# VectorE makes w and v first in a quad, scans behind q and c11, and two weight casts a quad later

### What is the reference?

```python
xn  = layernorm(x)                                   # x: 8 x 2048 x 2048, float32
q, k, v = xn @ Wq.T + bq, xn @ Wk.T + bk, xn @ Wv.T + bv
kv  = cumsum((elu(k) + 1) * v, axis=1)               # along the sequence
s   = ((elu(q) + 1) * kv * SCALE) @ Wo.T + bo
h   = fwht(xn * SU_ug) / 64
u   = silu((h @ W_gate.T) * gate_scale) * ((h @ W_up.T) * up_scale)     # 8192 wide
f   = (fwht(u * SU_dp) / 64) @ W_down.T * down_scale
out = x + s * silu(f)
```

### What was edited?

On VectorE the combination v moves ahead of the low half of a side product (z_low), of the epilogue of the quad before's result 11 and of a build piece. The scans of a value quad leave its epilogue: one runs in the next quad behind q, the other behind c11. On ScalarE the casts of the second job's first half of the weights move from the end of quad n % 4 == 3 to the middle of the next quad, beside those of its second half.

```diff
@@ ScalarE
                 if n % 4 == 0 and n >= 4:
+                    wcast(nxt - 1, 0)
                     wcast(nxt - 1, 1)
...
                 evacuate(n, 6)
-                if n % 4 == 3:
-                    wcast(nxt + 1, 0)
@@ VectorE, epilogue of a value quad
                     s_pv.inc(e.scalar_tensor_tensor(tile, src, bvc[:, et:et + 1], tile, op0=ALU.add,
                                                     op1=ALU.mult))
-                    if p in (11, 22):
-                        scan(half, 2 * half_of(n))
...
-            def scan(half, c):
+            def scan(n, half):
+                if n < 0 or kind(n) != "v":
+                    return
+                c = 2 * half_of(n)
@@ VectorE, a quad
                 s_w.inc(e.tensor_tensor(mw[n % 2], bank(n, 1)[:], mw[n % 2], op=ALU.add))
-                z_low(n, 1)
-                if n >= 1:
-                    epilogue(n - 1, 11)
-                build(n, 1)
...
                 s_v.inc(e.tensor_tensor(vr[n % 2], bank(n, 2)[:], mw[n % 2], op=ALU.add))
+                z_low(n, 1)
+                if n >= 1:
+                    epilogue(n - 1, 11)
+                build(n, 1)
...
                 final(n - 1, 1)
+                scan(n - 1, 0)
                 build(n, 3)
...
                 s_c11.inc(e.tensor_tensor(prev[n % 2][:, 0:512] if d0 else qb[n % 2], bank(n, 2)[:], qb[n % 2],
                                           op=ALU.add))
+                scan(n - 1, 1)
                 epilogue(n, 21)
```

### What did one profiled run look like?

One profiled execution on the slowest core, in us unless ns is written; L12 is line 12 of the kernel. 1 busy time (PEld: TensorE's weight loads), 2 busy tenths in 40 slices (PEclk: granted clock), 3 DMA queues, 4 the chain that ended last, 5 costly groups with the idle time before them and its releaser, 6 DMA issues.

```text
span 3599.9 us, 53549 instructions; the slowest of 8 cores (3554.3 to 3599.9 us)
## 1 busy us (share of the span) xinstructions
PE 3358.3 (93%) x15296; PEld 1506.4 (42%) x15296; DVE 1985.5 (55%) x2639; ACT 1281.3 (36%) x2143; POOL 1975.3 (55%) x1529
## 2 busy tenths in 40 slices
PE   2899899998999999999999999998999999899776
PEld 2344343443444444444444444443444444343332
DVE  6677676777444444444444444445363553745766
ACT  5343545343333333333333333332344322222332
POOL 4646454646554555545555455555564666766453
PEclk9889999999999999999999999999999999999888
DMA  7245665454444444444444444455353656657788
GB/s 245 92 128 161 177 175 180 149 172 155 123 123 123 141 123 123 123 123 141 124 123 118 129 141 123 123 158 181 124 193 123 218 210 223 240 207 263 212 236 226
DMA packets 196728, 582.58 MB, mean 162 GB/s; under 512 B 20576, under 2 KB 115040, under 8 KB 151904
## 3 DMA queue, kind: packets, MB, share of 16 engines
q1 hardware_dynamic: 172096, 524.36, 44.0%
q0 software_dynamic: 2048, 33.56, 6.1%
q10 hardware_dynamic: 22304, 21.26, 2.6%
HBM read 465.85 MB, written 180.36 MB: 180 GB/s over the span
## 4 chain that ended last, share of the span: by engine, by line
PE 75%; DMA 9%; DVE 7%; issue 5%; ACT 2%; SPq 2%; POOL 1%; DVEq 0%; ACTq 0%; POOLq 0%
PE ps L659 72%; DMA out<-f 3%; PE ps_s L608 1%; DVE bset L911 1%; DMA raw<-wj 1%; PE ps_s L613 1%; DMA wbf<-wdb 1%; DMA f<-acc 1%; DVE stats L1008 1%; ACT re L690 1%; DVE re L933 1%; DMA sl<-s 1%; DVE stg L1073 1%; DMA z<-zhl 1%; SPq L417 0%
## 5 line engine op out<-in xcount | busy, mean ns | idle before, releaser
L659 PE MATMUL ps<-bset,wring 128*128 128x512 bf16 x14336 | 3267.5, 384 | 95.2 <-DVE bset L911 27.6
L515 POOL TENSOR_TENSOR wring<-raw 128x512 bf16<-128x512 f32 x1280 | 1741.1, 1388 | 1284.1 <-PE ps L659 1062.9
L659 PEld LDWEIGHTS ps<-bset,wring 128*128 128x128 bf16 x14336 | 1412.2, 99 | 1847.1 <-issue 266.1
L1060 DVE TENSOR_TENSOR stg<-ps,stg 128x512 f32<-128x512 f32 x256 | 176.7, 690 | 615.8 <-PE ps L659 585.5
L848 ACT COPY stg<-ps 128x512 f32<-128x512 f32 x256 | 149.4, 584 | 834.2 <-PE ps L659 834.0
L803 ACT CAST wring<-raw 128x512 bf16<-128x512 f32 x512 | 289.2, 619 | 315.1 <-DMA raw<-wj 281.3
L1073 DVE TENSOR_TENSOR stg<-ps,stg 128x512 f32<-128x512 f32 x256 | 176.1, 688 | 185.6 <-PE ps L659 181.1
L1089 DVE TENSOR_TENSOR stg<-stg,ps 128x512 f32<-128x512 f32 x256 | 175.0, 684 | 184.4 <-PE ps L659 184.3
L530 POOL TENSOR_TENSOR f<-f,stg 128x512 f32<-128x512 f32 x96 | 128.4, 1346 | 228.9 <-DVE stg L1098 163.2
L791 ACT COPY raw<-ps_s 128x512 f32<-128x512 f32 x256 | 149.3, 587 | 272.8 <-PE ps_s L613 250.9
L1105 DVE TENSOR_TENSOR stg<-ps,stg 128x512 f32<-128x512 f32 x240 | 165.1, 688 | 139.6 <-PE ps L659 139.5
(11 more groups left out here) (70 smaller groups left out, 1370.6 us busy)
## 6 DMA issues: line engine op xcount, KB each, us to landing
raw<-wj SPq DMA_DIRECT2D x192, 1024.0 KB, 6.5
acc<-f SPq DMA_DIRECT2D x48, 1024.0 KB, 4.4
wdb<-wd POOLq DMA_DIRECT2D x64, 512.0 KB, 6.6
y<-yst SPq DMA_DIRECT2D x256, 128.0 KB, 2.6
wbf<-wdb SPq DMA_DIRECT2D x64, 512.0 KB, 5.9
bset<-y SPq DMA_DIRECT2D x32, 1024.0 KB, 10.6
f<-acc SPq DMA_DIRECT2D x32, 1024.0 KB, 5.1
z<-zhl SPq DMA_DIRECT2D x64, 256.0 KB, 4.3
```

The lines of the kernel that those rows point to most:

```text
L515: s_ws.inc(e.tensor_tensor(wring[j % 2][:, w * 1024 + u * 512:w * 1024 + (u + 1) * 512], raw[u][:, a * 512:(a + 1) * 512], raw[u][:, b * 5 ...
L659: ins = e.matmul(bank(n, role)[:], wring[j % 2][:, w * 1024 + k * 128:w * 1024 + (k + 1) * 128], b5d[:, b, h, k, :], start=(first and k == ...
L1060: s_w.inc(e.tensor_tensor(mw[n % 2], bank(n, 1)[:], mw[n % 2], op=ALU.add))
```

### How long did it take before?

| | before |
|---|---|
| time, median of 3 runs | 3587.09 us (3584.57 to 3587.82) |
| the profiled execution's own time | 3601.81 us |
| its span on the slowest core (core 1) | 3599.9 us |
| spans of the eight cores | 3554.3 to 3599.9 us |
| mean granted TensorE clock, cores | 0.966 to 0.985 |
| TensorE busy (core 1) | 3358.3 us, 93% |
| VectorE busy | 1985.5 us, 55% |
| GpSimd busy | 1975.3 us, 55% |
| ScalarE busy | 1281.3 us, 36% |

### Did it help?

Faster: a run takes 0.63% less time than it did.

The time is 3588.05 us before (median of eight runs, 3584.05 to 3598.35 us) and 3569.72 us after (median of five, 3565.17 to 3572.70 us). Three more runs after, and some runs of the kernels further down, were disturbed, with the cores of a die at a lower clock, and every time and ratio here leaves such runs out. The ratio is 0.9937, with a 95% interval of 0.9917 to 0.9956, which is 22.6 us (15.8 to 29.8 us) of 3588.05 us; the two medians lie 18.3 us apart. The profiled execution took 3566.82 us; its spans run from 3536.3 to 3565.0 us over the eight cores (core 7 is the slowest), and the mean granted clocks from 0.973 to 0.984.

What follows compares the result with a forecast made beforehand. The prediction took TensorE to bound the kernel. It summed 20 us for v and 6 us for the copy, less 5 us of returned delay, to a 21 us gain: 3587 - 21 = 3566 us, range 3546 to 3584 us.

Steps and rivals of the forecast that it cites:

- TensorE stands 25.5 us for v, and 20 of them are gained: Query, key and value products, 180 to 1000 us: v ahead of low half, epilogue and scan gains 20 of 25.5 us.
- The example, a scan between w and v: At 464 us a 3.09 us scan runs between w and v; v starts at 467.28 us, TensorE resumes 0.85 us late.
- Of 17.6 us for ScalarE's copy, 6 are gained: 180 to 1000 us: moved casts no longer precede the next quad's copy; 6 of 17.6 us gained, VectorE's combinations still delay it.
- The parts are separate terms that add up: Gains for v and the copy, less the charge for moved scans, were summed: 20 + 6 - 5 = 21 us.
- 5 us come back as a late w or a late copy: Next quad: 28 scans of 2.75 us each, now ahead of r and c22, return part of their delay; 5 us charged.
- The way named for no gain: After v quads, two 3.1 us scans push c22 and next w past TensorE's fifth step: 1.5 us in some 14 quads, 21 us.
- the casts a quad later were to cost nothing: ScalarE's casts, moved a quad later, still have some ten microseconds before their use, so no cost was charged.
- Behind the query, key and value products nothing waits for what moves: Through gate, up and down products nothing waits for the moved work; reachable TensorE waits lie from 180 to 1000 us.

### Why was the prediction right?

It foretold a gain of 21 us and 3566 us. The runs have a median of 3569.7 us, and the ratio of 0.9937 to the time before stands for 22.6 us (15.8 to 29.8 us). The main cause is that v ahead of the epilogues and the scans out of the way between v and q work together: with v's order alone the kernel took 1.0044 of the time before, with the scans alone 0.9983, with both and without the casts two runs took 3563.7 and 3562.5 us against 3583 to 3593 us. In quads 12 to 36, the middle of the key, value and query products (mean of the cores of one profiled execution, 360.6 us before), the order alone loses 0.9 us, the scans alone gain 4.1 us, both gain 17.1 us, and with the casts 24.5 us.

- *TensorE stands 25.5 us for v, and 20 of them are gained.* Right: the mean over the cores went from 25.9 us to nothing. The example, a scan between w and v, was the lesser half, though: 7 of the 26 us lay in quads with a scan, and most of the rest stood behind query quads, whose epilogues sat between w and v. With only the scans moved the 7 us went, but as much came back behind query quads, and the sum stayed at 25.8 us.
- *Of 17.6 us for ScalarE's copy, 6 are gained.* Mis-sized: the mean went from 15.9 to 5.2 us, 10.7 us. With the casts alone it fell to 9.1 us, with order and scans but old casts it rose to 18.0 us. So it is the casts that bring this part; the whole time doesn't show it.
- *The parts are separate terms that add up.* This step failed. With v's order alone both scans stayed between v and q: q started 12.2 us behind w, against 10.8 us in such a quad before and 4.5 us after the whole change, TensorE then waited for what is queued behind q, its waits rose by 11 us (3.3 us of them in quads 12 to 48), and in quads 12 to 48 the clock withheld 16.1 us in place of 7.5. The sum came out only because all parts were in the change.
- *5 us come back as a late w or a late copy.* Too small: from 180 to 1000 us new waits of 20 us appeared (w from 0.3 to 11.8 us, cast weights from 1.3 to 5.8 us, value epilogues from nothing to 4.0 us). The way named for no gain, scans that push c22 and the next w past TensorE's fifth step, did come, but smaller than its 21 us: 8.6 us of the waits for w stand in the quad behind one that holds scans. And the casts a quad later were to cost nothing; the cast weights came late by these 4.5 us more, 2.2 of which were there with order and scans and the old casts.
- *Behind the query, key and value products nothing waits for what moves.* Wrong: quads 168 to 240 took 7.3 us longer. It comes from one build piece of the next activation set that went behind v; put ahead of v again, with the rest of the change kept, those quads took 951.6 us in place of 962.5 and the whole kernel 0.9913 of the time before. Quads 48 to 60 took 3.0 us longer, of which 2.4 us are there with the scans alone. Another 4.0 us, behind quad 240, are no sign of the change: the clock withheld 4.3 us more there.

So the 21 us were met partly by luck: larger gains and larger losses than named nearly cancel. In the stretch that it looked at, 180 to 1000 us, TensorE's waits fell by 19.2 us. In quads 12 to 48 they fell by 21.1 us, and with 2.8 us of clock that makes most of the 25.7 us gained there. The first quads, from 103 us on, were left out of the reading, and they hold a gain as well: on cores that were granted 0.97 or more of the clock the first twelve quads took 178.3 and 182.0 us before and 166.1 to 170.5 us after, some 11 us, and about 7 us of it were there with the scans alone. An estimate from these stages, 25.7 + 11 - 3.0 - 7.3, is 26 us.

The clock is not the gain. In the profiled execution before, six of eight cores ran through the first twelve quads at a granted clock of 0.81, after the change two of eight, which makes 15.3 us of stage time. But over the timed runs, by the span and the mean granted clock of each core, the clock withheld 79 us a core after the change (five runs) and 77 and 74 us in two sets of runs before (18 and 5), while the mean span of the cores fell from 3571.0 and 3569.6 us to 3550.8 us.

### What carries over to other kernels?

On an engine that takes its work in program order, moving one awaited result ahead can just hand the wait to the next one, as v did to what stood behind q. Work that is moved has to land where no result waits for it, so read how far each deadline of a period lies from the slot that the moved work gets. Keep in the waiting time in front of a result whatever fits and has a deadline of its own, as the build piece did, and look for it in stages of the program other than the one that the change is for.

### What did the runs show of the hardware?

**A granted clock between the levels.** TensorE's clock has two levels, 1.2 and 2.4 GHz, shares of 0.5 and 1. From 140 to 260 us of the kernel before, six cores show a granted share of 0.80 or 0.81, between the two. On core 1 it came behind a fall to 0.5 at about 110 us, in the 6.6 us for which TensorE stood for the first w; cores 4 and 5, of the second die, had the same fall and not the 0.81. Busy times in that stretch, of cores 1 and 4 (the last three numbers are clock, DMA share, GB/s):

```profile
core 1: us, PE busy (x) PEld busy (x) DVE busy (x) ACT busy (x) POOL busy (x), PEclk, DMA share, GB/s
140.00:260.00 120.00, 119.35 (x455) 49.07 (x453) 87.09 (x105) 46.62 (x79) 66.75 (x56) 0.81 0.36 113
...
core 4: us, PE busy (x) PEld busy (x) DVE busy (x) ACT busy (x) POOL busy (x), PEclk, DMA share, GB/s
140.00:260.00 120.00, 108.08 (x487) 47.21 (x486) 91.80 (x118) 50.51 (x86) 72.08 (x61) 0.99 0.40 122
```

Core 1 is busier and gets fewer matmuls done, 455 against 487: at the lower clock it hardly waits, so waits of a stage say little there. In this stretch all eight cores showed it with the casts alone, two with the whole change, none in the other four kernels, each in one profiled execution; near the end of the run two cores of the whole change and two with the scans alone showed it too. The Trainium skill, page "TensorE: Matmul & The Clock Gate", Part 1, tells of a third state of 13/16 that takes a whole die; the share agrees, but it was not a whole die: cores 4 and 5 ran at 0.99 and 0.97 beside cores 6 and 7 at 0.80 and 0.81. From 1000 to 2400 us all eight cores of the kernel before, with TensorE busy for 1393 to 1400 of the 1400 us, were granted 1.00.

**A scan beside GpSimd.** The same scan of 1024 elements takes two times. From the timeline before:

```profile
432.03 2.29 DVE L972 TENSOR_TENSOR_SCAN f<-ones,f 128x1024 f32<-128x1024 bf16 x1
```

The one in the earlier trace rows took 3.09 us. On that core the 11 scans during which GpSimd's weight sums stood still took 2.31 us on average, the 14 that they covered 3.13 us, worked out from starts and lengths of both; the 7 others, covered in part, took either time (2.29 to 2.35 or 3.10 to 3.17 us). The Trainium skill, page "GPSIMD Engine Reference", section 1, says that GpSimd shares its SBUF interfaces with VectorE and contends with instructions of two SBUF inputs, which this scan is; the durations agree, though no run was made to test it.
